# Order of splits and one-hots in the first pair, and who issues the last tile's packing transfers

**Profile.** The page is one execution under the profiler, slowest core; times in us unless marked ns, Lnnn a source line. Parts: engine busy times, 40 slices in busy tenths (PEclk is TensorE's granted clock), DMA queues, the critical chain, the costliest instruction groups (busy, mean ns, idle before and its releaser), DMA issues.

```text
span 414.2 us, 8478 instructions
## 1 busy us (share of the span) xinstructions
PE 378.8 (91%) x3202; PEld 371.7 (90%) x3202; DVE 287.4 (69%) x498; ACT 210.3 (51%) x387; POOL 280.2 (68%) x298
## 2 busy tenths in 40 slices
PE   0647868998999999999999999999999999999997
PEld 0646858998999999999999999999999999999996
DVE  5979185972989278964889188964889187954163
ACT  2246374145753576346653476436753475426640
POOL 5877777777777777777777677776777677770010
PEclk9959988899999999999999999999999999999999
DMA  7997422233222422233222422232222422220000
GB/s 204 271 253 254 154 64 65 72 84 126 70 62 64 161 58 66 70 91 119 68 60 64 151 57 64 74 99 100 74 61 61 149 62 62 69 58 9 20 13 8
DMA packets 20895, 38.21 MB, mean 92 GB/s; under 512 B 7238, under 2 KB 13348, under 8 KB 19980
## 3 DMA queue, kind: packets, MB, share of 16 engines
q0 software_dynamic: 9312, 18.92, 17.2%
q1 hardware_dynamic: 11390, 18.96, 15.8%
q10 hardware_dynamic: 174, 0.07, 0.1%
HBM read 34.83 MB, written 0.01 MB: 84 GB/s over the span
## 4 chain that ended last, share of the span: by engine, by line
PE 77%; DVE 11%; DMA 4%; issue 3%; ACT 3%; SPq 1%; DVEq 0%
PE tp L598 29%; PE gp L628 21%; PE h1p L640 9%; PE tp L609 7%; PE h2p L650 6%; DVE onehot L386 5%; DMA dots<-in_tbl 4%; DVE dots L349 4%; PE h1p L638 3%; ACT feats L503 2%; DVE h L406 1%; SPq L284 1%; DVE table_part L437 1%; PE gp L735 1%; DVE h2w L410 1%
## 5 line engine op out<-in xcount | busy, mean ns | idle before, releaser
L327 POOL DMA_INDIRECT rows<-in_tbl,idx x288 | 277.6, 964 | 93.8 <-issue 85.0
L386 DVE TENSOR_SCALAR onehot<-hot_ids,row_of 125x516 fp32r<-125x516 int32 x272 | 180.4, 737 | 2.3 <-DMA hot_ids<-in_hot_ids 1.7
L598 PE MATMUL tp<-onehot,table_part 125*128 125x256 f32 x1088 | 143.0, 292 | 22.3 <-DVE table_part L437 19.4
L503 ACT ACTIVATE feats<-tp 128x256 f32<-128x256 f32 (+2 forms) x176 | 103.9, 735 | 110.1 <-PE tp L598 97.6
L598 PEld LDWEIGHTS tp<-onehot,table_part 125*128 125x128 f32 x1088 | 136.8, 197 | 23.9 <-issue 20.2
L628 PE MATMUL gp<-feats 128*123 128x104 f32 x1024 | 118.2, 274 | 5.4 <-ACT feats L503 4.3
L628 PEld LDWEIGHTS gp<-feats 128*123 128x123 f32 x1024 | 114.4, 191 | 7.5 <-issue 5.0
L349 DVE COPY dots<-gp 27x208 f32<-27x208 f32 x128 | 73.4, 574 | 67.9 <-PE gp L628 65.5
L503 ACT ACTIVATE dots<-gp 27x208 f32<-27x208 f32 x128 | 75.5, 590 | 45.7 <-PE gp L628 44.7
L640 PE MATMUL h1p<-z,w1z 126*128 126x128 f32 x360 | 50.0, 274 | 0.0
L609 PE MATMUL tp<-ident,rows 128*128 128x128 f32 x288 | 45.5, 277 | 4.4 <-ACT feats L503 4.1
(11 more groups left out here) (40 smaller groups left out, 56.6 us busy)
## 6 DMA issues: line engine op xcount, KB each, us to landing
hot_ids<-in_hot_ids SPq DMA_DIRECT2D x7, 1038.0 KB
rows<-in_tbl,idx POOLq DMA_INDIRECT x288, 2.6
rows<-in_tbl SPq DMA_DIRECT2D x2, 448.0 KB
dots<-in_tbl SPq DMA_DIRECT2D x2, 448.0 KB
hot_ids<-in_hot_ids SPq DMA_DIRECT2D x1, 778.5 KB
w1z<-in_W_pairs SPq DMA_DIRECT2D x1, 768.0 KB, 14.6
dense<-in_dense_by_tile SPq DMA_DIRECT2D x1, 640.0 KB, 4.5
z<-dots SPq DMA_DIRECT2D x16, 39.0 KB
```

What stands on the lines that cost most here:

```text
L327: pool.indirect_dma_start(rows[u][:, row_at[f] * D:(row_at[f] + 1) * D], None, io[f"tbl_{f - 1}"][:, :], bass.IndirectOffsetOnAxis(idx[u][ ...
L386: made = dve.tensor_scalar(to, found, row_of32[0:K, c:c + 1], None, ALU.is_equal)
L503: return act.activation(dst, src, ACT.Copy)
L598: last = pe.matmul(tp[b][:, m * 2 * P:(m + 1) * 2 * P], part[:, rows_at:rows_at + D], onehot[v][:, hots:hots + 2 * P], start=c == 0 and n ...
```

**Old kernel.**

| | us |
|---|---|
| time, median of 3 runs (lowest, highest) | 414.93 (414.38, 415.18) |
| the profiled execution's own time | 415.97 |
| its span | 414.2 |
| TensorE busy in the span (matmul) | 378.8 (91%) |
| VectorE busy | 287.4 (69%) |
| ScalarE busy | 210.3 (51%) |
| VectorE, `onehot`, 272 instructions | 180.4 |
| last dots of tile 0 asked of TensorE (first Gram matmul) | starts at 47.97 |
| first layer-1 matmul on the last tile's packed pieces | starts at 403.90, no gap before it |

**Reference program.**

```python
e = jnp.stack([tbl_0[ids[:, 0]], ..., tbl_25[ids[:, 25]]], axis=1)       # (2048, 26, 128)
sd = jnp.einsum('bfd,bd->bf', sparse_values, dense_features)
ss = jnp.einsum('bfd,bgd->bfg', sparse_values, sparse_values)
pairs = ss[:, iu, ju]                                                     # upper triangle
z = jnp.concatenate([dense_features, sd, pairs], axis=1)
h = jnp.concatenate([z, r_dense_features], axis=1)
h = jnp.maximum(h @ W_top1 + b_top1, 0.0)    # 607 -> 512
h = jnp.maximum(h @ W_top2 + b_top2, 0.0)    # 512 -> 256
y = h @ W_top3                               # 256 -> 1
```

**Modification.** In the first pair VectorE makes the one-hots of hot groups 2 and 3 ahead of these groups' splits instead of behind them. Its sum `w1d` moves from behind the dots of tile 1 to behind the dots of tile 0. ScalarE does four table roundings instead of six before it places the dense features of tile 0; roundings 4 and 5 follow the emptying of the first gathered group, and 6 and 7 that of hot group 1 (before: hot group 0). For the last tile GpSimd now issues pieces 0, 3, 6 and 9 of 11 (before SyncE), SyncE 1, 4, 7 and 10 (before ScalarE), and ScalarE 2, 5 and 8 (before GpSimd).

```diff
--- before.py
+++ after.py
@@ -112,7 +112,7 @@
     LAYER1_AFTER = (1, 3, 5, 6), (0, 1, 2, 4)
     LAYER1_AFTER_LAST = (0, 1, 2, 2)
 
-    QUEUES = ("sp", "act", "pool")
+    QUEUES = ("pool", "sp", "act")
     HALF = 8
     HALVES = P // PER // HALF
 
@@ -457,17 +457,17 @@
                 for s in range(2, 4):
                     split_step(s)
                 for i in range(2, NH):
+                    make_onehot(0, i)
                     for f in HOT_PAIRS[i]:
                         split_step(hot.index(f))
-                    make_onehot(0, i)
                 dve.wait_ge(ids_loaded, 16)
                 next_rows(0, 0)
                 copy_grams(0, 0)
+                dve.wait_ge(weights_loaded, 16 * len(weight_loads))
+                dve.tensor_tensor(w1d[:, :], w1d[:, :], h1[:, :], ALU.add).then_inc(w1d_ready, 1)
                 make_onehot(1, 0)
                 next_rows(1, 0)
                 copy_grams(1, 1)
-                dve.wait_ge(weights_loaded, 16 * len(weight_loads))
-                dve.tensor_tensor(w1d[:, :], w1d[:, :], h1[:, :], ALU.add).then_inc(w1d_ready, 1)
                 make_onehot(1, 1)
 
             def pair(k):
@@ -544,18 +544,21 @@
                 for u in range(2):
                     t = 2 * k + u
                     if isinstance(t, int) and t == 0:
-                        for s in range(6):
+                        for s in range(4):
                             split_step(s)
                         act.wait_ge(dense_loaded, 16)
                         place_dense(0, 0)
                     for kind, i in OF_TILE[u]:
                         if kind == "hot":
                             empty_hot(k, i)
-                            if isinstance(k, int) and k == 0 and i == 0:
+                            if isinstance(k, int) and k == 0 and i == 1:
                                 for s in range(6, HOT):
                                     split_step(s)
                             continue
                         empty_cold(k, u, i)
+                        if isinstance(t, int) and t == 0 and i == 0:
+                            for s in range(4, 6):
+                                split_step(s)
                         if i == 2 and not there(t + 1):
                             relu1(t - 2)
                     if there(t - 2) and there(t + 1):
```

**After the run.** Change in run time: -1.0%.

| | before | after |
|---|---|---|
| median of 12 runs, us | 416.12 | 411.91 |
| lowest, highest | 414.38, 418.89 | 410.29, 414.18 |
| ratio after / before | | 0.990 (95% interval 0.9876 to 0.9923) |
| profiled execution, its own time | 415.97 | 413.35 |
| its span | 414.2 | 411.5 |

The kernel became 1.0% faster: 4.2 us between the medians, 2.6 to 2.7 us between the two profiled executions. The profiled execution after is one of the slower of its twelve, so its trace shows 2.7 us of the 4.2. All of that is there by Gram 2; what follows, the tail included, takes the same time in both. Gram 0, 1 and 2 here are the groups of matmuls that form the dots of tiles 0, 1 and 2.

A forecast was written before the change was run, and what follows sets the result against it. TensorE was taken to bound the kernel from about 70 us on. The terms 3.7 + 2.0 - 0.3, less about 0.9 for the clock, gave 4.5 us less: 410.4 us, range 408.2 to 413.4.

The forecast's parts named there:

- The tile-0 chain: Tile 0: one-hots ahead of splits fill VectorE's table waits, so the last hot group ends near 42.3, 3.7 us less.
- What of it reaches the end: Tile 0's gain carried to the kernel's end: 3.7 us, less about 0.9 for the last hot group's possible lower clock.
- The fear about the last hot group: Tile 0: little TensorE work between 33 and 37 us may lower the clock, costing about 0.9 us, at worst all 3.7.
- The w1d sum: Start of pair 1: with the sum earlier TensorE goes on 2 us sooner, soon meeting VectorE's next one-hots; 2 us gained.
- The tail: Last tile's packing: GpSimd starts 0.7 us behind other queues with the largest piece; nothing gained, some 0.3 us perhaps lost.

**Why the prediction was right, and where it wasn't.**

**The outcome and its main cause.** The forecast was 4.5 us less, and 410.4 us in a range of 408.2 to 413.4; measured were 4.2 us less and 411.91. Of the 1.5 us between 410.4 and 411.91, 1.2 lie in the time before, 414.93 us as the median of the first three runs and 416.12 of twelve. The main cause is the order of work in the first pair, VectorE's above all, in two places that were timed apart. With VectorE's one-hots put ahead of its splits and ScalarE's roundings moved, alone, the kernel took 413.4 us where the kernel before took 417.0, by the ratio 3.2 us less; with the w1d sum moved ahead alone it took 415.2, by the ratio 2.2 us less. Here the first trace is that of the changed kernel's profiled execution of 413.35 us, the second that of another execution, of 412.09 us. Gram 0, 1 and 2 are the matmuls that form the dots of tiles 0, 1 and 2, and the last hot group is tile 0's last products with the hot tables.

**The tile-0 chain** (one-hots fill VectorE's waits for tables; the last hot group ends near 42.3 instead of 46.04, 3.7 us less). In the first trace right: it ended at 41.68, and Gram 0 began 4.4 us earlier; in the second the group ran slowly and Gram 0 began only 1.1 us earlier. VectorE's four splits and two one-hot groups ended at 37.99 in the first trace where 38.7 had been summed, and TensorE's second hot group, forecast for 21.4, began at 20.08.

**What of it reaches the end** (about 0.9 us was taken off, for the last hot group at a lower clock). This is the step that missed a mechanism. Gram 1 began only 1.2 us earlier in the first trace: the last transposes of tile 1 waited 3.60 us for a gathered row. The last gather of tile 1 started at 54.81 us and landed at 58.15; before, it started at 53.02 and TensorE ran these transposes only at 59.44. The gather was first late because TensorE had become early, then 1.8 us later because GpSimd met five stretched gathers (1.68 to 2.83 us, the last beside the moved w1d sum) instead of three and one of 1.06, and it took 3.34 us to land where the median is 2.6. The size of this wait changes from run to run: 2.08 us with the orders in tile 0 alone, none in the second trace. The forecast had followed TensorE and VectorE, and not asked when GpSimd's rows come. That its sum came close to the whole gain is in part luck: the 0.9 us was taken off for the clock alone, and 3.1 us were lost to this wait in the first trace, 2.7 us to the clock in the second.

**The clock.** The fear about the last hot group was justified, but it differs between executions: 4.95 us at a granted clock of 1.00 in the first trace, 7.67 us at 0.60 in the second, with no gather wait behind it, and Gram 1 at 60 us in both. Gram 1 itself ran below the full clock before and after the change (9.28 us at 0.76 and 9.76 at 0.72, where Gram 2 takes 7.1), a cost that the forecast did not see. With 64 unused matmuls added in TensorE's waits of the first two tiles the clock was 1.0, Gram 1 took 7.03 us and the kernel 410.8 us. The Trainium skill says in "TensorE: Matmul & The Clock Gate", section "Part 1: The HAM clock gate": "the default state is throttled, and activity releases the throttle". The traces agree: granted clock 0.72 in Gram 1 after waits of 3.60 and 1.07 us, 1.00 with most of these waits filled.

**The w1d sum** (TensorE goes on 2 us sooner, then meets VectorE's one-hots; 2 us). Right in mechanism and size: the hot products of pair 1 began as Gram 1 ended and took 4.0 us instead of 5.6, the next group waited 1.6 us for one-hots, and the timed gain of this part alone was 2.2 us.

**The tail** (nothing gained, 0.3 us lost because GpSimd, the last queue to start, now brings the largest piece). The loss did not come: from Gram 2 to the end are 316.1 us after and 316.0 before, and the first packed matmul shows no wait. By these traces the change of queues is worth nothing; no run made it alone.

**What stays open.** How the lost part of the tile-0 gain divides between gathers and clock. Without three gathers of tile 1 the changed kernel took 411.8 us beside 412.0, with the wait gone but the clock low. With the clock held by added matmuls, taking the gathers away too gave 409.8 beside 410.8, a small gain in which the four times of each do not overlap. So each limit seems to cover part of the other. It is also open how much of the 4.2 us is itself a higher clock, as the kernel before was not run with added matmuls. Over the span the mean granted clock had a median of 0.975 in 39 executions of the kernel before and of 0.983 in 16 of the changed one; at 0.987 to 0.988 three of the former took 413.4 to 414.8 us and six of the latter 410.3 to 412.1, which is 2.8 us between their means.

**What to carry to other kernels.**

When one engine does two kinds of work in program order, put the kind whose inputs are already there ahead of the kind that waits for a load; add up the chain and then ask of every other supplier of the same consumer, here GpSimd's gathers, when its part comes. A wait of TensorE costs twice where the matmuls behind it run at the lower clock: in the kernel before, 2.0 us of waiting for the w1d sum were followed by hot products at a granted clock of 0.69 that took 1.6 us more than the same ones at 1.00. And two limits close together can hide each other: leaving out three gathers gained 0.2 us alone and 0.95 us with the clock held, so finding nothing when one limit is taken away does not show that it costs nothing.

**What the hardware showed that was not expected.**

GpSimd's gathers take 0.94 us each, but many that run beside VectorE's subtractions and sums of two SBUF tiles last until about 0.8 us after these end. The timeline of GpSimd, kernel after:

```profile
27.20 2.23 POOL L327 DMA_INDIRECT rows<-in_tbl,idx  x1 [0.30 <-issue]
...
35.97 2.83 POOL L327 DMA_INDIRECT rows<-in_tbl,idx  x1 [0.30 <-issue]
...
51.58 1.68 POOL L327 DMA_INDIRECT rows<-in_tbl,idx  x1 [0.30 <-issue]
```

The same view of the kernel before, where the first of these pairs of subtractions has a wait between the two and the w1d sum comes later:

```profile
23.70 1.06 POOL L327 DMA_INDIRECT rows<-in_tbl,idx  x1 [0.30 <-issue]
...
32.55 2.67 POOL L327 DMA_INDIRECT rows<-in_tbl,idx  x1 [0.30 <-issue]
```

In the kernel after they end at 29.43, 38.80 and 53.26; the subtractions beside them end at 28.60 and 37.99, and the w1d sum at 52.44, each 0.8 us sooner. Beside one-hots, which read one tile and a column of scalars and run longer in all (5.35 us for a group of 8), gathers stay at 0.94. The order of work on VectorE so sets GpSimd's pace too: the fifth and sixth splits back to back stretched a gather to 2.23 us, and with a wait between them to 1.06. It isn't a stop for every gather: in the kernel after one that began at 25.95, 0.30 us ahead of the splits, took 0.94 us, and with three subtractions added one of 0.96 us passed among them. What decides which gather passes is not shown. The Trainium skill bears on this in "SBUF — State Buffer", section "Who interferes with whom": a VectorE instruction with two SBUF inputs contends with a GpSimd instruction that reads SBUF. The stretched gathers agree, as an indirect gather has its row numbers in an SBUF tile; those that passed show that not each is held.
